# Graph attention on one core: high and low table halves made per tile by ScalarE and VectorE, none by GpSimd

**Trace summary.** How to read it: one execution, slowest core, us unless ns; L and a number is a source line. 1 busy time by engine, 2 the same in 40 slices (tenths; PEclk the granted TensorE clock), 3 DMA queues, 4 the chain that set the end, 5 groups by cost and what they waited for, 6 DMA issues and landing times. The chain is left out here.

```text
span 329.1 us, 6910 instructions
## 1 busy us (share of the span) xinstructions
PE 269.1 (82%) x2230; PEld 227.4 (69%) x2230; DVE 283.0 (86%) x613; ACT 225.5 (69%) x227; POOL 115.5 (35%) x171
## 2 busy tenths in 40 slices
PE   0734988466579996999999989998999999899950
PEld 0732864355457785888878878887888788788840
DVE  2859688999999978999999799999989998999450
ACT  3063679966554969797887888879987889454020
POOL 0035008977760424342633253325327212002020
PEclk9995997969889999999999999999999999999995
DMA  6899599999695799999999999999999994100101
GB/s 188 238 276 295 169 219 248 239 228 215 155 230 131 162 281 311 311 268 273 294 303 261 307 295 290 242 282 283 295 292 293 297 310 128 24 0 1 32 2 33
DMA packets 23454, 71.61 MB, mean 218 GB/s; under 512 B 4880, under 2 KB 5008, under 8 KB 23440
## 3 DMA queue, kind: packets, MB, share of 16 engines
q1 hardware_dynamic: 15120, 44.19, 50.2%
q0 software_dynamic: 8320, 27.27, 31.0%
HBM read 69.34 MB, written 2.10 MB: 217 GB/s over the span
## 5 line engine op out<-in xcount | busy, mean ns | idle before, releaser
L938 PE MATMUL ps<-BD,hi_mask 128*128 128x258 f16 x1024 | 232.8, 275 | 25.1 <-DVE hi_mask L590 19.9
L940 PE MATMUL ps<-BD,lo_mask 128*128 128x258 f16 x1024 | 232.9, 276 | 0.0
L938 PEld LDWEIGHTS ps<-BD,hi_mask 128*128 128x128 fp8e4 x1024 | 101.1, 99 | 43.9 <-issue 29.6
L374 ACT ACTIVATE adj<-raw 128x2048 fp8e4<-128x2048 int32 x56 | 105.7, 1901 | 17.9 <-DMA raw<-in_adj 15.8
L940 PEld LDWEIGHTS ps<-BD,lo_mask 128*128 128x128 fp8e4 x1024 | 100.6, 98 | 15.6
L822 POOL DMA_DIRECT2D raw<-in_adj x104 | 59.0, 569 | 107.9 <-ACT adj L374 104.7
L579 DVE TENSOR_SCALAR lo_mask<-s_bc,nt_col 128x512 uint8<-128x512 f32 (+1 forms) x160 | 85.2, 597 | 0.0
L331 ACT ACTIVATE lo_mask<-s_bc,H 128x512 int8 (+1 forms) x96 | 76.9, 856 | 11.7 <-PE ps L940 11.7
L590 DVE SCALAR_TENSOR_TENSOR hi_mask<-AT,lo_mask 128x512 uint32<-128x512 uint32 x64 | 51.9, 811 | 2.2
L461 DVE STREAM_TRANSPOSE AT<-adj 128x256 uint32<-128x256 uint32 x128 | 48.5, 416 | 4.1 <-ACT adj L374 4.1
L587 DVE SCALAR_TENSOR_TENSOR lo_mask<-AT,lo_mask 128x512 uint32<-128x512 uint32 x64 | 45.0, 703 | 6.7 <-ACT lo_mask L331 6.2
(11 more groups left out here) (95 smaller groups left out, 131.1 us busy)
## 6 DMA issues: line engine op xcount, KB each, us to landing
raw<-in_adj SPq DMA_DIRECT2D x152, 256.0 KB, 9.0
raw<-in_adj POOLq DMA_DIRECT2D x104, 256.0 KB, 9.8
x_sb<-in_x SPq DMA_DIRECT2D x16, 128.0 KB, 3.1
out<-res SPq DMA_DIRECT2D x32, 64.0 KB, 8.4
small<-in_weights SPq DMA_DIRECT2D x1, 132.5 KB, 2.3
```

The source lines that it names most:

```text
L374: nc.scalar.activation(adj8[:, r % RING, :], raw[:, r % RING].rearrange("p s j -> p (s j)"), ACT.Sign, saturate=False).then_inc(raw_conver ...
L938: T.matmul(ps[:, g, 0:2 * PAD], his[:, k, P * g:P * g + P], tables[:, K * c + k, 0], start=first, stop=final)
L940: last = T.matmul(ps[:, 4 + g, 0:2 * PAD], los[:, k, P * g:P * g + P], tables[:, K * c + k, 1], start=first, stop=final)
```

**Old kernel.**

- time, median of 3 runs: 333.64 us (331.53 to 334.65)
- time of the profiled execution: 330.9 us
- its span: 329.1 us
- busy PE / DVE / ACT / POOL: 269.1 / 283.0 / 225.5 / 115.5 us
- granted TensorE clock, 80 to 95 us / 95 to 300 us: 0.89 / 1.00
- conversion to bytes (L374, ACT): 1901 ns each, 56 of them
- signs by ScalarE (L331): 856 ns each
- products (L793, POOL): 15 of 1351 ns
- low halves, part 0 (L801, POOL): 8 of 1272 ns
- low halves, part 1 (L629, DVE): 8 of 873 ns
- high halves (L361, ACT): 7 of 1066 ns

**Reference program.**

```python
h = jnp.maximum(_layernorm(x), 0.0)
H = h @ W_w.T + W_b
e = (H @ a_src)[:, None] + (H @ a_dst)[None, :] + a_b
e = jnp.where(adj_matrix == 0, -jnp.inf, e)
e = jnp.where(e >= 0, e, 0.2 * e)
out = x + softmax(e, axis=1) @ H
```

**Modification.** The high halves are written straight from H by ScalarE, one activation per tile and part, with the factor as a scale column (8 of 128x129 for each group of 4 tiles, in place of one or two wide copies). The low halves of both parts are made by VectorE, one fused multiply-and-subtract per tile and part (8 for each group). GpSimd makes no products and no low halves; the `prod` ring is gone, and GpSimd only starts its loads and adds the residual. The first group's high halves stand on ScalarE's queue ahead of two spreads of s.

```diff
--- before.py
+++ after.py
...
@@ -111,8 +110,6 @@
         res = sb("res", [P, 4, F])
         H = sb("H", [P, TILES, F + 3])
         s_col, t_col = H[:, :, S], H[:, :, T_]
-        prod = xn[:].rearrange("p t f -> p (t f)")[:, 0:PRODS * 2 * K * PAD].rearrange(
-            "p (r x k f) -> p r x k f", r=PRODS, x=2, k=K)
         small = sb("small", [P, SMALL])
         W_sb = small[:, 0:F]
         b_col, a_cols, ab_bc = small[:, F:F + 1], small[:, F + 1:F + 3], small[:, F + 3:F + 4]
...
@@ -340,12 +333,20 @@
             nc.scalar.activation(BD_col[:, 1], t_col, ACT.Exp, bias=glob[:, 1:2], scale=SLOPE).then_inc(BD_ready, 1)
             act.wait_ge(AC_logs, 1)
             nc.scalar.activation(AC_col[:], AC_col[:], ACT.Exp).then_inc(AC_ready, 1)
+
+            def tables_hi(c):
+
+                for t in range(K * c, K * c + K):
+                    for part in range(2):
+                        last = nc.scalar.activation(BD[:, t, part, 0, :], H[:, t, 0:PAD], ACT.Copy,
+                                                    scale=BD_col[:, part, t:t + 1])
+                last.then_inc(tables_hi_ready, 1)
+
+            act.wait_ge(H_ready, H_GROUPS)
+            act.wait_ge(BD_ready, 1)
+            tables_hi(0)
             spread_s(4)
             spread_s(5)
-
-            for part in range(2):
-                act.wait_ge(*((prod_ready, 1) if part else (first_products, 1)))
-                nc.scalar.activation(BD[:, 0:K, part, 0, :], prod[:, 0, part], ACT.Copy).then_inc(first_hi_ready, 1)
             act.wait_ge(H_ready, -(-K * LEAD // HG))
             act.wait_ge(sbc_ready, 1)
             signs_of(0, 0, 0, ACT_SIGNS[0])
...
@@ -354,13 +355,6 @@
             act.wait_ge(flag_ready, 1)
             fast = act.value_load(flag[0:1, 0:1], min_val=0, max_val=1)
             with act.If(fast == 1):
-
-                def tables_hi(c):
-
-                    act.wait_ge(prod_ready, c + 1)
-                    nc.scalar.activation(BD[:, K * c:K * c + K, :, 0, :],
-                                         prod[:, c % PRODS].rearrange("p x k f -> p k x f"),
-                                         ACT.Copy).then_inc(tables_hi_ready, 1)
 
                 def bytes_of(m, r, first=False):
 
...
@@ -608,11 +602,7 @@
             V.scalar_tensor_tensor(out=flag[:, 0:1], in0=glob[:, 2:3], scalar=SPREAD, in1=vec[:, 8:9],
                                    op0=ALU.is_le, op1=ALU.mult).then_inc(flag_ready, 1)
 
-            signs_of(0, 0, 0, (1,))
-            dve.wait_ge(BD_ready, 1)
-            V.tensor_tensor(prod[:, 0, 0], H[:, 0:K, 0:PAD], BD_col[:, 0, 0:K].unsqueeze(2).to_broadcast([P, K, PAD]),
-                            ALU.mult).then_inc(first_products, 1)
-            signs_of(0, 0, 0, (2, 3)).then_inc(dve_signs, 1)
+            signs_of(0, 0, 0, (1, 2, 3)).then_inc(dve_signs, 1)
             dve.wait_ge(*converted(7))
             turn(0, 7)
             dve.wait_ge(halves_turned, 8)
...
@@ -625,9 +615,14 @@
 
                 def tables_lo(c):
 
-                    dve.wait_ge(*((tables_hi_ready, c) if c else (first_hi_ready, 2)))
-                    V.tensor_tensor(BD[:, K * c:K * c + K, 1, 1, :], prod[:, c % PRODS, 1],
-                                    BD[:, K * c:K * c + K, 1, 0, :], ALU.subtract).then_inc(D_ready, 1)
+                    dve.wait_ge(BD_ready, 1)
+                    dve.wait_ge(tables_hi_ready, c + 1)
+                    for t in range(K * c, K * c + K):
+                        for part in range(2):
+                            last = V.scalar_tensor_tensor(out=BD[:, t, part, 1, :], in0=H[:, t, 0:PAD],
+                                                          scalar=BD_col[:, part, t:t + 1], in1=BD[:, t, part, 0, :],
+                                                          op0=ALU.mult, op1=ALU.subtract)
+                    last.then_inc(D_ready, 1)
 
                 def turn_next(m, parity, r):
 
...
@@ -653,7 +648,7 @@
                         turn_next(m, parity, r - lag)
                     if build:
                         tables_lo(c)
-                        dve.wait_ge(B_ready, c + 1)
+                        dve.wait_ge(D_ready, c + 1)
                     if c == 0:
                         dve.wait_ge(halves_turned, 8 * ss + 8)
                     if r == EVICT:
...
@@ -735,9 +730,7 @@
             with dve.Else():
 
                 dve.wait_ge(halves_turned, 8)
-                dve.wait_ge(prod_ready, 2)
-                dve.wait_ge(first_hi_ready, 2)
-                dve.wait_ge(B_ready, 1)
+                dve.wait_ge(tables_hi_ready, 1)
                 V.tensor_scalar(w_dst_bc[:], ones[:], w_aug[:, F + 1:F + 2], None, ALU.mult).then_inc(w_dst_ready, 1)
                 dve.wait_ge(tbc_ready, 8)
                 pen_v = g_pen[:].rearrange("p (c k q b) -> p q c b k", c=C, k=K, q=Q)
...
@@ -787,30 +780,10 @@
                 nc.gpsimd.tensor_tensor(xn[:, at, :], xn[:, at, :], rstd[:, at].unsqueeze(2).to_broadcast([P, 4, F]),
                                         ALU.mult).then_inc(pool_xn_ready, 1)
 
-            def product(c, parts=(0, 1)):
-
-                for part in parts:
-                    last = nc.gpsimd.tensor_tensor(
-                        prod[:, c % PRODS, part], H[:, K * c:K * c + K, 0:PAD],
-                        BD_col[:, part, K * c:K * c + K].unsqueeze(2).to_broadcast([P, K, PAD]), ALU.mult)
-                last.then_inc(prod_ready, 1)
-
-            def low_B(c):
-
-                pool.wait_ge(*((tables_hi_ready, c) if c else (first_hi_ready, 1)))
-                nc.gpsimd.tensor_tensor(BD[:, K * c:K * c + K, 0, 1, :], prod[:, c % PRODS, 0],
-                                        BD[:, K * c:K * c + K, 0, 0, :], ALU.subtract).then_inc(B_ready, 1)
-
             pool.wait_ge(rstd_ready, 1)
             for g in POOL_XN:
                 normalise(g)
 
-            pool.wait_ge(H_ready, H_GROUPS)
-            pool.wait_ge(BD_ready, 1)
-            product(0, (1,))
-            product(1)
-            pool.wait_ge(first_products, 1)
-            low_B(0)
             pool.wait_ge(flag_ready, 1)
             fast = pool.value_load(flag[0:1, 0:1], min_val=0, max_val=1)
             with pool.If(fast == 1):
...
@@ -832,16 +805,7 @@
                                                 ALU.add).then_inc(res_ready, 1)
 
                 pool.sem_inc(res_ready, 4)
-                product(2)
-                for c in range(1, C):
-                    low_B(c)
-                    if c + 2 < C:
-
-                        pool.wait_ge(B_ready, c)
-                        pool.wait_ge(D_ready, c)
-                        product(c + 2)
-                    loads(0, FIRST - 1 + c, FIRST + c)
-                loads(0, FIRST + C - 1, ADDED)
+                loads(0, FIRST, ADDED)
                 with pool.Fori(0, FULL) as m:
                     residual(m)
                     loads(m, ADDED, ADDED + 8)
...
@@ -926,7 +890,6 @@
                         his = hi_mask[:, c % RING].bitcast(f8).rearrange("p (i k) -> p k i", k=K)
                         if c == 0:
 
-                            pe.wait_ge(B_ready, 1)
                             pe.wait_ge(D_ready, 1)
                         for g in range(K):
                             if c == 0:
```

More of the change, by code:

```diff
@@ L68, in graph_attention_kernel @@
     LEAD = RING - 1
-    PRODS = 3
     ACT_SIGNS = (1, 2)
@@ L170, in graph_attention_kernel @@
         dve_converted = sem("dve_converted")
-        first_products = sem("first_products")
-        first_hi_ready = sem("first_hi_ready")
         act_gate = sem("act_gate")
@@ L186, in graph_attention_kernel @@
         AC_ready = sem("AC_ready")
-        prod_ready = sem("prod_ready")
-        B_ready = sem("B_ready")
         D_ready = sem("D_ready")
```

**Estimate beforehand.** Prediction: VectorE bounds the kernel from step 0's masks to step 7's, then TensorE and loads. Seven steps save 8 us, the start gives back about 1, balance perhaps 1: 333.6 - 6 = 327.6, predicted 327.5 us, range 323 to 332.5.

**After the run.** Change in run time: -1.0%.

The kernel after takes 326.56 us (median of 4 runs, 325.96 to 327.63) beside 333.34 us (median of 4, 331.53 to 334.65) for the kernel before. The ratio given with them is 0.9897 (95% interval 0.9852 to 0.9942); the two medians alone would give 0.980. In a later comparison on one chip the same two kernels gave 327.21 and 331.78 us, ratio 0.9837 (0.9761 to 0.9913). The two profiled spans are 325.2 and 329.1 us. So the kernel is faster; by how much is less sure: 3.9 us by the spans, 4.6 and 6.8 us by the two pairs of medians.

What follows compares the result with a forecast made beforehand.

Steps and rivals of the forecast that it cites:

- VectorE sets the pace until the masks of step 7: From step 0's masks to step 7's, VectorE sets the pace, 44.9 us for seven steps; much of a slow step is stretching.
- The two rows that the prediction read: Two VectorE comparisons in the kernel before last 3.84 us, where three last 1.34 later; GpSimd was multiplying at the time.
- Eight fused instructions take 2.1 us: VectorE's low halves in each step: eight 128x128 instructions of 344 ns, overlapped some 0.26, 2.1 us in place of about 0.6.
- ScalarE's eight short pieces take 2.2 us: ScalarE's high halves in each step: some 2.2 us; with 1.9 for a conversion and 1.3 for signs, 5.4 us.
- A step takes 5.3 us, seven steps 37 us, 8 less than before: Steps 1 to 7: VectorE 5.1 us and ScalarE 5.4 a step, taken as 5.3; seven last 37 us, 8 less.
- The start gives back about 1 us: Up to step 0's masks: signs behind ScalarE's first tables and first low halves of 2.1 us cost about 1 us.
- the balance between two full engines 1 more: In the steps where VectorE and ScalarE are both full, balancing them costs perhaps 1 us more.
- After that the gain stays: After step 7's masks, TensorE and the loads set the pace as before, so the 6 us gain stays.
- Faster, 327.5 us, six less than before: Whole kernel: 333.6 - 6 = 327.6 us, predicted as 327.5; chance 0.70 for faster by over 1%.
- The way to a slower time: Short pieces cost full latency, both engines waiting for each other: steps near 7 us, kernel at 337; slower by over 1%: 0.08.

**Why the prediction was right.**

The main cause: GpSimd's two-operand arithmetic held up VectorE, which sets the pace while the tables are made, and the change took it away. Put back onto the kernel after with no engine reading its results, it made that kernel 343.5 us instead of 326.6. Memsets in the same places, which read nothing, left it at 329.7 us. About three fifths of what this could free was spent again on making both halves in short pieces: with both halves in wide pieces and no GpSimd arithmetic the kernel takes 317.0 us, against 331.8 to 333.3 us for the kernel before and 326.6 us after. So some 16 us lie in the relief with wide pieces, and about 10 of them go back into short ones. This split is an estimate, since the wide pieces leave out the factor and so make wrong tables.

- *VectorE sets the pace until the masks of step 7, and it is slow because its instructions are stretched while GpSimd works.* Right. In those seven steps of the kernel before VectorE had 0.2 us of idle time, its comparisons averaged 1040 ns and its second mask instruction 1587 ns; after, 507 and 692 ns. The Trainium skill, "SBUF — State Buffer", section "SBUF: two separate sides", says that the two engines share a port pair under an exclusive lock, held for the whole instruction, which concerns VectorE's fast single-tensor modes against any GpSimd instruction and its two-tensor instructions only against one that reads. On which instructions are held the traces agree: with unused memsets on GpSimd the two-tensor instructions stayed at 341 and 691 ns and the comparisons rose from 507 to 708 ns; with unused arithmetic on GpSimd the fused instructions, the second mask instruction and the comparisons grew (470, 1185 and 744 ns). On how long they don't all agree: some were held past more than one GpSimd instruction, up to 4.77 us. The two rows that the prediction read, two comparisons of 3.84 us beside two products, show the products beside the first one only: it ended 0.3 us after them, at 88.65 us, and the second (2.64 us) was held past GpSimd's load starts and its next subtraction.
- *Eight fused instructions take 2.1 us.* Right: 2.15 to 2.20 us, 344 ns each. *ScalarE's eight short pieces take 2.2 us.* A little low: 2.3 to 2.4 us from start to start with 389 ns for each, longer than the 247 ns of the 64-element row that the estimate leaned on. The Trainium skill, "VectorE: DVE Perf Modes", section "The TRN2 errata — SBUF-src ops pay a fixed extra latency per instruction", has both engines pay a fixed cost for each instruction that reads SBUF, so that small pieces are dear. The traces agree: eight pieces on VectorE take 2.2 us, and two wide ones over the same elements (without the factor) 1.3.
- *A step takes 5.3 us, seven steps 37 us, 8 less than before.* This is the term that was mis-sized. Seven steps took 41.7 us (56.27 to 97.98), 3.2 less than the 44.9 before. Steps 4 to 7 take 5.25 us each, as forecast; steps 1 to 3 take 6.9 ((76.97 - 56.27) / 3). The average step was used for the first ones too. But step 1 carries two groups of tables (its own and the first), and ScalarE, which at 57.95 us only begins the second group, runs without a gap through the following groups, the conversions and the signs, so that VectorE waits 0.6 to 0.8 us at a time in the first three steps, for tables in the first two and for a conversion in the third. With ScalarE's high halves in wide pieces those three steps took 18.3 us instead of 20.7.
- *The start gives back about 1 us, and the balance between two full engines 1 more.* The masks of step 0 ended 0.7 us earlier, not 1 later, but 0.6 of the 0.7 us stood there before the first factor, ahead of the changed part; from the first factor to those masks it took 6.6 us in place of 6.7. So nothing was given back and nothing gained: what the shorter comparisons saved went, for the most part, into a wait of 4.27 us for ScalarE's signs, which stand behind its first tables. Moving one spread of s ahead of those tables shortened this part by 1.0 us in the profile, and the time not visibly. The 1 us for the balance between two full engines was too little; it is part of the 4.7 us by which the seven steps were longer than forecast.
- *After that the gain stays.* Right. From the end of the masks of step 7 to the end both kernels take 227.2 us.
- *Faster, 327.5 us, six less than before.* The direction, the range and the mechanism were right. The size came closer than its terms: steps that took 4.7 us more than the 37 forecast were covered by the 2 us taken off for the start and the balance and by the width of the measurement, and that is partly luck; 6 us lies between the 3.9 us of the spans and the 6.8 us of the first medians. The runs don't settle the size better than that: the ratio's intervals reach from 0.976 to 0.994.
- *The way to a slower time, steps near 7 us because both engines wait for each other.* The first three steps did average 6.9 us, but only VectorE waited; ScalarE was busy without a gap from 60 to 98 us. From step 4 on VectorE was full, and a ScalarE with less to do changed almost nothing (20.8 us for four steps against 21.0).

Not tried: the products left on GpSimd and only their subtraction moved, which would split the relief between the two kinds of GpSimd instruction.

**What to carry to other kernels.**

An engine that looks busy may be held up by its neighbour: compare the mean length of one instruction form in the suspect stretch with the same form elsewhere in the trace (comparisons of 1040 ns here, 531 ns from 110 to 300 us of the same trace) before believing the busy share. In this kernel GpSimd arithmetic beside a full VectorE was no free help, even where no engine waited for it (17 us); work of GpSimd that only writes cost 3 us, and beside load starts alone the mask instructions kept their 0.69 us. When such work moves to other engines, count the pieces: short ones gave back about 10 of some 16 us here, and a first round that carries two portions is to be summed by itself and not taken at the average.

**What had not been expected of the hardware.**

- VectorE's transposes were untouched by GpSimd: 412, 421, 413 and 414 ns in the kernel before, after, with unused arithmetic and with memsets.
- One VectorE instruction can be held past several of GpSimd's in a row. In the kernel before, one mask instruction of 0.69 us lasted 4.77 us (timeline of DVE, then of POOL):

```profile
...
63.83 4.77 DVE L590 SCALAR_TENSOR_TENSOR hi_mask<-AT,lo_mask 128x512 uint32<-128x512 uint32 x1
...
```

```profile
...
63.19 1.25 POOL L822 DMA_DIRECT2D raw<-in_adj  x2
64.46 1.14 POOL L801 TENSOR_TENSOR BD<-xn,BD 128x516 f16<-128x516 f32 x1
65.56 2.04 POOL L793 TENSOR_TENSOR xn<-H,BD_col 128x516 f32<-128x516 f32 x2
67.55 1.11 POOL L822 DMA_DIRECT2D raw<-in_adj  x2
...
```

It begins while GpSimd starts loads, stays through one subtraction and two products, and ends at 68.60 us, 1.0 us after the second product, when GpSimd starts loads again. It is not alone: in the kernel before, the comparison that begins at 88.55 us, 0.9 us ahead of GpSimd's subtraction and beside its load starts, takes 2.64 us, and with unused arithmetic on GpSimd a fused instruction that begins at 71.90 us, 0.6 us ahead of a subtraction, takes 1.86 us. Each began beside load starts with arithmetic next on GpSimd's queue. Why they lost to work that starts later by the record stays open; where a GpSimd instruction really begins is less exact in the profile.
